# A graph network in four layers on one core: two running sums ordered by drains in place of semaphores, and the edge coefficients made four times instead of 52

### What does this kernel compute?

```python
# x: (6250, 64) f32; src, dst, edge types: (106250,) i32
def L0(feat, weight, src, dst, etypes):        # 16 relations, weight (16, 64, 64)
    h = feat[src]
    for r in range(16):
        m = m + where(etypes == r, 1.0, 0.0)[:, None] * (h @ weight[r])
    return segment_sum(m, dst, num_segments=6250)

def L3(feat, W, coeff, h_bias, loop_weight, src, dst, etypes):   # coeff (8, 2), W (2, 64, 64)
    msg = coeff[etypes][:, :, None] * feat[src][:, None, :]
    agg = segment_sum(msg, dst, num_segments=6250)               # (6250, 2, 64)
    h = agg.reshape(6250, 128) @ W.reshape(128, 64)
    return h + h_bias + feat @ loop_weight

x = layernorm(x + L0(x, ...)); x = layernorm(x + L1(x, ...))     # L1: cosine attention
x = layernorm(x + L2(x, ...)); x = layernorm(x + L3(x, ...))     # L2: attention with 6 heads
```

### What does the change do?

In both running sums each step has a `drain` on DVE ahead of it where it waited on the semaphore of the step before. The semaphores `lin0` and `lin3` are raised only where another engine waits for them (at chunk ends; in the first layer also at a chunk's first column). In the fourth layer the two coefficients of each edge are made for 208 columns (13 chunks) at once, at the chunks 0, 13, 26 and 39, in four PSUM banks, with drains between the three operations; the multiplication by them stays one for each chunk, and alone raises `m3`.

```diff
--- before.py
+++ after.py
@@ -480,8 +480,18 @@
         NBUF = 4
         GB = arena(13200, NBUF, CH * D)
 
-        def lin_at(c, j):
-            return 16 * c + j
+        HALF = CH // 2 - 1
+
+        def ends_at(c, j):
+
+            return j == CH - 1 or (c == NCH - 1 and j == HALF)
+
+        def lin0_at(c, j):
+
+            return 2 * c if j == 0 else 2 * c + 1 + (c == NCH - 1 and j > HALF)
+
+        def lin3_at(c, j):
+            return c + 1 + (c == NCH - 1 and j > HALF)
 
         def ring0(c):
 
@@ -493,7 +503,7 @@
             buf = ring0(c)
             if c >= N0:
                 e.wait_ge(S[f"s_{b}"], 16 * (c // N0))
-                e.wait_ge(S["lin0"], lin_at(c - N0 + 1, 0))
+                e.wait_ge(S["lin0"], lin0_at(c - N0 + 1, 0))
             for j in range(CH):
                 gather(buf[:, j, :], tab, idx[:, c * CH + j:c * CH + j + 1],
                        "late" if c == NCH - 1 and j >= CH // 2 else f"g_{b}")
@@ -510,15 +520,17 @@
                 if c == NCH - 1 and j == CH // 2:
                     e.wait_ge(S["late"], 16 * CH // 2)
                 if c or j > 1:
-                    e.wait_ge(S["lin0"], lin_at(c, j) - 1)
-                v.scalar_tensor_tensor(out=buf[:, j, :], in0=buf[:, j - 1, :] if j else prev[:, CH - 1, :],
-                                       scalar=gf[:, c * CH + j:c * CH + j + 1], in1=buf[:, j, :],
-                                       op0=ALU.mult, op1=ALU.add).then_inc(S["lin0"], 1)
+                    v.drain()
+                m = v.scalar_tensor_tensor(out=buf[:, j, :], in0=buf[:, j - 1, :] if j else prev[:, CH - 1, :],
+                                           scalar=gf[:, c * CH + j:c * CH + j + 1], in1=buf[:, j, :],
+                                           op0=ALU.mult, op1=ALU.add)
+                if j == 0 or ends_at(c, j):
+                    m.then_inc(S["lin0"], 1)
 
         def linear_chunk_y(e, st, c):
             n = CH // 2 if c == NCH - 1 else CH
             for j in range(0, CH, n):
-                e.wait_ge(S["lin0"], lin_at(c, j + n - 1))
+                e.wait_ge(S["lin0"], lin0_at(c, j + n - 1))
                 load(e, columns_view(st, c * CH + j, n), ring0(c)[:, j:j + n, :].rearrange("p j d -> p (j d)"), f"s_{c % N0}")
 
         Tl0 = ring0(NCH - 1)[:, CH - 1, :]
@@ -1538,10 +1550,15 @@
 
         S3 = arena(0, 3, CH * NBS * D)
         E8 = arena(6200, NC).bitcast(I32)
-        OH3 = PS[0][:, 64:64 + CH * R3].rearrange("p (j r) -> p j r", r=R3)
-        rel = PS[0][:, 32:32 + R3]
-        PR3 = arena(7200, NBS, CH * R3)
-        CW3 = PS[0][:, 0:NBS * CH].rearrange("p (b j) -> p b j", b=NBS)
+        QC = NC // 4
+        OH3 = arena(17400, QC, R3)
+        rel = PS[2][:, 256:256 + R3]
+        PR3 = arena(19100, NBS, QC * R3)
+
+        def cw3(q):
+
+            return PS[(0, 1, 5, 6)[q]][:, 0:NBS * QC].rearrange("p (b j) -> p b j", b=NBS)
+
         cov = co[:].rearrange("p (r b) -> p b r", b=NBS)
         Tl3 = S3[:, (NCH - 1) % 3, :][:, (CH - 1) * NBS * D:CH * NBS * D]
         xtl = arena(8000, 2, 512)
@@ -1554,7 +1571,7 @@
             b = c % NBUF
             buf = GB[:, b, :].rearrange("p (j d) -> p j d", j=CH)
             if c >= NBUF:
-                e.wait_ge(S["m3"], 4 * (c - NBUF + 1))
+                e.wait_ge(S["m3"], c - NBUF + 1)
             for j in range(CH):
                 gather(buf[:, j, :], xt3, Si[:, c * CH + j:c * CH + j + 1],
                        "late" if c == NCH - 1 and j >= CH // 2 else f"g_{b}")
@@ -1563,12 +1580,17 @@
             b = c % NBUF
             buf = GB[:, b, :].rearrange("p (j d) -> p j d", j=CH)
             cur, prv = s3v(c), s3v(c - 1)
-            m3c.then(lambda: v.tensor_tensor(OH3, bc(E8[:, c * CH:(c + 1) * CH].unsqueeze(2), [P, CH, R3]),
-                                             bc(rel.unsqueeze(1), [P, CH, R3]), ALU.is_equal))
-            m3c.then(lambda: v.tensor_tensor(PR3.rearrange("p b (j r) -> p b j r", r=R3),
-                                             bc(OH3.unsqueeze(1), [P, NBS, CH, R3]),
-                                             bc(cov.unsqueeze(2), [P, NBS, CH, R3]), ALU.mult))
-            m3c.then(lambda: v.reduce_sum(CW3, PR3.rearrange("p b (j r) -> p b j r", r=R3), AX))
+            q, at = divmod(c * CH, QC)
+            if at == 0:
+                v.drain()
+                v.tensor_tensor(OH3, bc(E8[:, q * QC:(q + 1) * QC].unsqueeze(2), [P, QC, R3]),
+                                bc(rel.unsqueeze(1), [P, QC, R3]), ALU.is_equal)
+                v.drain()
+                v.tensor_tensor(PR3.rearrange("p b (j r) -> p b j r", r=R3), bc(OH3.unsqueeze(1), [P, NBS, QC, R3]),
+                                bc(cov.unsqueeze(2), [P, NBS, QC, R3]), ALU.mult)
+                v.drain()
+                v.reduce_sum(cw3(q), PR3.rearrange("p b (j r) -> p b j r", r=R3), AX)
+            v.drain()
             n = CH // 2 if c == NCH - 1 else CH
             e.wait_ge(S[f"g_{b}"], gathered_before(3, b) + 16 * CH * (c // NBUF + 1) - 16 * (CH - n))
             if c >= 3:
@@ -1576,24 +1598,24 @@
             for k in range(0, CH, n):
                 if k:
                     e.wait_ge(S["late"], 16 * CH)
-                m3c.then(lambda: v.tensor_tensor(cur[:, k:k + n, :].rearrange("p j (b d) -> p j b d", b=NBS),
-                                                 bc(buf[:, k:k + n, :].unsqueeze(2), [P, n, NBS, D]),
-                                                 bc(CW3[:, :, k:k + n].rearrange("p b j -> p j b").unsqueeze(3), [P, n, NBS, D]),
-                                                 ALU.mult))
-                e.wait_ge(S["m3"], 4 * (c + 1) + (k > 0))
+                v.tensor_tensor(cur[:, k:k + n, :].rearrange("p j (b d) -> p j b d", b=NBS),
+                                bc(buf[:, k:k + n, :].unsqueeze(2), [P, n, NBS, D]),
+                                bc(cw3(q)[:, :, at + k:at + k + n].rearrange("p b j -> p j b").unsqueeze(3), [P, n, NBS, D]),
+                                ALU.mult).then_inc(S["m3"], 1)
                 for j in range(k, k + n):
                     if c == 0 and j == 0:
                         continue
-                    if c or j > 1:
-                        e.wait_ge(S["lin3"], lin_at(c, j) - 1)
-                    v.scalar_tensor_tensor(out=cur[:, j, :], in0=cur[:, j - 1, :] if j else prv[:, CH - 1, :],
-                                           scalar=gf[:, c * CH + j:c * CH + j + 1], in1=cur[:, j, :],
-                                           op0=ALU.mult, op1=ALU.add).then_inc(S["lin3"], 1)
+                    v.drain()
+                    m = v.scalar_tensor_tensor(out=cur[:, j, :], in0=cur[:, j - 1, :] if j else prv[:, CH - 1, :],
+                                               scalar=gf[:, c * CH + j:c * CH + j + 1], in1=cur[:, j, :],
+                                               op0=ALU.mult, op1=ALU.add)
+                    if ends_at(c, j):
+                        m.then_inc(S["lin3"], 1)
 
         def basis_chunk_y(e, c):
             n = CH // 2 if c == NCH - 1 else CH
             for j in range(0, CH, n):
-                e.wait_ge(S["lin3"], lin_at(c, j + n - 1))
+                e.wait_ge(S["lin3"], lin3_at(c, j + n - 1))
                 load(e, columns_view(s3, c * CH + j, n), s3v(c)[:, j:j + n, :].rearrange("p j d -> p (j d)"), f"s_{c % 3}")
 
 
@@ -1655,7 +1677,7 @@
 
         def last3_t(e):
 
-            e.wait_ge(S["lin3"], NC - 1)
+            e.wait_ge(S["lin3"], lin3_at(NCH - 1, CH - 1))
             t.transpose(PS[2][:, 0:P], Tl3, ident[:]).then_inc(S["pmd"], 1)
             e.wait_ge(S["ata"], 1)
             t.matmul(PS[2][:, P:P + D], TT3, WB[:], start=True, stop=True).then_inc(S["pmd"], 1)
@@ -1939,7 +1961,7 @@
         vc = Chain(None, S["v"])
         n0c, n1c, n3c = Chain(None, S["n0"]), Chain(None, S["n1"]), Chain(None, S["n3"])
         rc, xc = Chain(None, S["f0v"]), Chain(None, S["f1v"])
-        wvc, fc, tuc, m3c = Chain(None, S["wv"]), Chain(None, S["fin"]), Chain(None, S["tu"]), Chain(None, S["m3"])
+        wvc, fc, tuc = Chain(None, S["wv"]), Chain(None, S["fin"]), Chain(None, S["tu"])
 
         def twin_v(e, i):
 
@@ -1963,7 +1985,7 @@
 
         @block.vector
         def _(e):
-            for c in (vc, rc, xc, n0c, n1c, n3c, wvc, fc, tuc, m3c):
+            for c in (vc, rc, xc, n0c, n1c, n3c, wvc, fc, tuc):
                 c.e = e
             v.memset(ones[:], 1.0).then_inc(S["init"], 1)
             v.memset(W0[0:D, R0 * D:], 0.0).then_inc(S["init"], 1)
@@ -2051,7 +2073,7 @@
                     node_rows_v(e, vc, 0)
                 linear_chunk_v(e, c)
             vc.hold()
-            e.wait_ge(S["lin0"], NC - 1)
+            e.wait_ge(S["lin0"], lin0_at(NCH - 1, CH - 1))
             for q in range(NG):
                 carried_v(e, TL0, q, Tl0)
             for q in range(NG):
```

### What did one profiled run look like?

How to read it: one execution, slowest core, us unless ns; L and a number is a source line. 1 busy time by engine, 2 the same in 40 slices (tenths; PEclk the granted TensorE clock), 3 DMA queues, 4 the chain that set the end, 5 groups by cost and what they waited for, 6 DMA issues and landing times.

```text
span 6085.7 us, 31273 instructions
## 1 busy us (share of the span) xinstructions
PE 1616.6 (27%) x6525; PEld 799.1 (13%) x6525; DVE 2856.3 (47%) x7339; ACT 1117.9 (18%) x3417; POOL 3510.7 (58%) x3637
## 2 busy tenths in 40 slices
PE   4631110000000000002476666666664401000002
PEld 1431110000000000001122222222222301000001
DVE  2354544134354445553255555555557633443435
ACT  1100000000000000001155555555555400000000
POOL 5356666746666666664644455444452575676664
PEclk7865555555555555555688888888887555555555
DMA  4312222221222222221133334333334221222222
GB/s 138 109 55 71 71 63 72 67 93 46 48 72 65 65 64 71 67 69 38 48 114 132 130 137 141 141 137 133 129 138 149 62 61 55 71 80 65 78 61 75
DMA packets 185111, 529.64 MB, mean 87 GB/s; under 512 B 70374, under 2 KB 74586, under 8 KB 168520
## 3 DMA queue, kind: packets, MB, share of 16 engines
q1 hardware_dynamic: 64952, 395.51, 17.3%
q0 software_dynamic: 117728, 129.84, 9.7%
q10 hardware_dynamic: 2224, 2.13, 0.1%
HBM read 185.57 MB, written 341.47 MB: 87 GB/s over the span
## 4 chain that ended last, share of the span: by engine, by line
DVE 28%; another core or an unknown queue 17%; issue 11%; PE 10%; ACT 6%; POOL 2%; DMA 1%; DVEq 0%; POOLq 0%; ACTq 0%
DVE AR L1589 11%; PE ps L1150 6%; DVE ps L778 6%; ACT AR L1296 3%; PE ps L1166 3%; DVE AR L847 2%; POOL AR L190 2%; ACT AR L1157 2%; DVE AR L1579 1%; DVE AR L800 1%; DVE AR L797 1%; DVE AR L835 1%; DVE ps L1571 1%; PE ps L1135 1%
## 5 line engine op out<-in xcount | busy, mean ns | idle before, releaser
L190 POOL DMA_INDIRECT AR<-xt,Si x2496 | 2397.1, 960 | 1649.8 <-issue 745.4
L190 POOL DMA_INDIRECT AR<-y,R x752 | 716.4, 953 | 492.2 <-issue 226.5
L1310 DVE SCALAR_TENSOR_TENSOR AR<-AR,gf 128x390 f32<-128x390 f32 x780 | 486.7, 624 | 620.7 <-issue 388.8
L1150 PE MATMUL ps<-AR,WLR 128*128 128x512 f32 x1248 | 710.6, 698 | 103.0 <-issue 72.3
L1589 DVE SCALAR_TENSOR_TENSOR AR<-AR,gf 128x128 f32<-128x128 f32 x831 | 294.9, 355 | 480.6 <-DVE AR L1589 384.1
L1296 ACT ACTIVATE AR<-AR 128x64 f32<-128x64 f32 x1664 | 509.2, 359 | 0.0
L1157 ACT ACTIVATE AR<-ps 128x512 f32<-128x512 f32 x624 | 376.0, 603 | 130.1 <-remote 54.4
L948 PE MATMUL ps<-AR,ones 128*128 128x384 f32 (+1 forms) x6 | 3.7, 759 | 1421.0 <-DVE AR L909 1421.0
L778 DVE SCALAR_TENSOR_TENSOR ps<-ps,gf,AR 128x64 f32<-128x64 f32 x831 | 242.5, 292 | 290.4 <-remote 151.3
L514 DVE SCALAR_TENSOR_TENSOR AR<-AR,gf 128x64 f32<-128x64 f32 x831 | 237.6, 286 | 263.7 <-DVE AR L514 170.3
L190 POOL DMA_INDIRECT AR<-s,endi x196 | 215.5, 1100 | 185.1 <-issue 111.7
(11 more groups left out here) (308 smaller groups left out, 3009.9 us busy)
## 6 DMA issues: line engine op xcount, KB each, us to landing
s<-AR SPq DMA_DIRECT2D x52, 3168.0 KB
AR<-xd SPq DMA_DIRECT2D x104, 512.0 KB
s<-AR SPq DMA_DIRECT2D x51, 1024.0 KB
AR<-xt,Si POOLq DMA_INDIRECT x2496
s<-AR SPq DMA_DIRECT2D x52, 528.0 KB
s<-AR SPq DMA_DIRECT2D x53, 512.0 KB
xd<-AR SPq DMA_DIRECT2D x52, 512.0 KB
y<-AR SPq DMA_DIRECT2D x24, 1024.0 KB
```

The costliest lines, as they stand in the source:

```text
L190: g.indirect_dma_start(out=o, out_offset=None, in_=table, in_offset=bass.IndirectOffsetOnAxis(ap=idx, axis=0)).then_inc(S[sem], 16)
L1150: t.matmul(PS[2 + k % 3][:], WLR[:, ch * P:(ch + 1) * P], XT2[:, u % 6, :], start=True, stop=True).then_inc(S["pm"], 1)
L1310: m = v.scalar_tensor_tensor(out=Sv[:, j, 0:HW], in0=Sv[:, j - 1, 0:HW], scalar=gf[:, c * CH + j:c * CH + j + 1], in1=Sv[:, j, 0:HW], op0= ...
```

### What were the times without the change?

| what | value |
|---|---|
| time, median of 3 runs | 6094.53 us (6052.88 to 6097.18) |
| the profiled execution, its own time | 6087.48 us |
| its span | 6085.7 us |
| POOL busy | 3510.7 us (58%) |
| DVE busy | 2856.3 us (47%), 7339 instructions |
| PE busy | 1616.6 us (27%) |
| ACT busy | 1117.9 us (18%) |
| running sum of the first layer (L514), first and last start | 273.5 to 1368.1 us |
| running sum of the fourth layer (L1589), first and last start | 4825.5 to 6000.6 us |
| chain that ended last | DVE 28%, another core or an unknown queue 17%, issue 11%, PE 10% |

### What was predicted before the run?

In the fourth layer DVE, by waits on itself, was taken to hold POOL, whose gathers would bound the layer after the change. 6094.5 - 75 (fourth layer) - 10 (first layer) gave about 6010 us, range 5930 to 6125 us.

### Did it help?

Run time went up by 0.92%.

| | before | after |
|---|---|---|
| time, median of 10 runs each | 6079.58 us | 6135.49 us (6125.65 to 6142.62) |
| ratio | | 1.0092, 95% interval 1.0077 to 1.0108 |
| span of the profiled execution | 6085.7 us | 6121.5 us |
| DVE instructions that the page counts, busy | 7339, 2856.3 us | 7195, 2836.8 us |
| instructions in the trace, all engines | 31273 | 32746 |

What follows compares the result with a forecast made beforehand.

Steps and rivals of the forecast that it cites:

- A drain need not travel through a semaphore, so I take a step at 0.4 to 0.7 us: Fourth layer's running sum on DVE: steps of 1.39 us fall to 0.4 to 0.7, a chunk to 9 to 14 us.
- Most of the 112.8 us comes back; I count 75: Fourth layer: bound by gathers after the change, POOL's 112.8 us wait for the multiplication mostly returns, 75 us gained.
- 10 us of gain: First layer: of POOL's 170.5 us wait for the running sum, 10 us gained; drains don't cure DVE's pauses.
- the rival: DVE's 1.39 us beat is its instruction rate; drains add instructions, near 6200 us; slower by over 1% given 0.17.

### Why was the prediction wrong?

It forecast 6010 us, with a range of 5930 to 6125 us: 1.1% under the 6079.58 us that the kernel before took beside it. The kernel took 6135.49 us, 0.92% slower.

**The main cause.** The kernel is slower because each step of the first layer's running sum now costs DVE two instructions where it cost one. Before, the wait was part of the step's own instruction; the drain is one of its own. The place is the part of the first layer where DVE makes the histogram beside the running sum (chunks 5 to 31): with 1046 instructions of DVE in place of 641 it went from 601.1 to 662.9 us in the two profiles, and 25.2 us came back behind it, so the layer ended 35.7 us later and the span grew by 35.8 us. Two kernels of a later series, where the kernel before took 6226 us, show it. With the drains in the first layer alone the kernel was slower by 0.31% (0.12 to 0.50%) and that part took 675.3 us, where it took 621.6 to 628.9 us with semaphores. With the semaphores kept and one more wait, long satisfied, ahead of each of those steps, that part took 672.6 us and the kernel was slower by 0.29% (0.12 to 0.46%). Both hold 1046 instructions of DVE in that part and no other change is common to them, so the added instruction is enough, and the drain's own work is not needed. In all eight kernels of the series the part took 621.6 to 628.9 us with 641 instructions (four kernels) and 669.7 to 676.6 us with 1046 (four kernels).

What the 61.8 us are made of, from the two traces: DVE's idle time ahead of the steps grew by 36.0 us (17.2 to 53.2). Of it the fast step, grown from 0.321 to 0.359 us, makes about 16 us, and 14 slow steps (1.40 us), where there was none, about 15 us. The idle time ahead of the histogram's compare, which waits for PE, grew by 22.4 us (275.7 to 298.1): 18 of its 50 waits were of 3 to 6 us where 2 had been, beside a long one of 14 to 27 us that both kernels have about once in two chunks. In the later series the first part is as large and the second smaller: 52 to 57 us ahead of the steps with the added instruction and 14 to 20 us without, and 306 to 313 us ahead of the compare where it was 299 to 304 us. Why the histogram's waits grew was not isolated.

**"A drain need not travel through a semaphore, so I take a step at 0.4 to 0.7 us": wrong, and this is the step that failed.** The idle time of 1.04 us ahead of a slow step was read as the travel of DVE's own semaphore. With drains the slow step took 1.40 us as before (0.35 us of the step, 0.71 us of the drain, 0.35 us of "issue"). In such a stretch DVE goes by a beat of 0.70 us, and the chunk lengths of four kernels can be counted in it:

| fourth layer | a slow chunk | in beats of 0.70 us | DVE instructions in it |
|---|---|---|---|
| coefficients by chunk, semaphores (before) | 28.0 us | 40 | 22, and 18 waits on DVE's last result |
| coefficients by quarter, drains (after) | 25.2 us | 36 | 35 |
| coefficients by quarter, semaphores | 23.8 us | 34 | 19, and 15 or 16 such waits |
| coefficients by chunk, drains | 29.4 us | 42 | 41 |

By this count a wait on the result just made costs a beat, and so does a drain. Exchanging one for the other gains nothing there. In a fast stretch a step of either running sum takes 0.038 us more with the drain than with the wait. The Trainium skill, "Vector Engine (DVE) Microarchitecture Reference", section "Instruction fetch and dispatch (NX sequencer)", says that the sequencer issues an instruction's semaphore wait before it reads the opcode, with the wait in the instruction's own bytes; the trace agrees: with 22 recorded instructions in a slow chunk, the 16 steps' waits had none of their own.

**"Most of the 112.8 us comes back; I count 75": nothing came back, although slow chunks did get shorter (28.0 to 25.2 us).** The 112.8 us are what GpSimd (POOL) waited for DVE's multiplication in the fourth layer, which frees a buffer of gathered rows. That wait was 115.0 us after, and 110.4, 107.3 and 98.2 us in the three kernels whose slow chunks took 25.2, 29.4 and 23.8 us; the layer took 1175.1 us before and 1178.7, 1184.5, 1185.5 and 1180.3 us in these. With the 48 rounds of coefficients gone, their 76.8 us of idle time went too, but the idle time ahead of the multiplication rose from 76.2 to 159.5 us. The slow beat comes with GpSimd's unbroken row of gathers: with three of four gathers left out, 15 steps were slow instead of 432 and the layer took 568.9 us. And it often ends after GpSimd has been made to pause. POOL's timeline of the kernel before, at the end of a slow stretch:

```profile
5671.81 0.94 POOL L190 DMA_INDIRECT AR<-xt,Si  x1 [0.30 <-issue]
5680.13 0.95 POOL L190 DMA_INDIRECT AR<-xt,Si  x1 [7.38 <-DVE AR L1579]
```

This is the fourth such pause in a row (7.6, 8.1, 8.1 and 7.4 us), and from 5679.9 us on DVE's steps are fast for 33 us, in which it catches up and GpSimd need not wait. Many fast stretches of these kernels began behind such pauses, but not all: after, the one that began at 5122 us had none of over 2 us in the 100 us ahead of it. A kernel with short slow chunks pauses GpSimd for less each time (4.0 us with chunks of 23.8 us, 5.3 with 25.2, 8.1 with 28.0 and 9.6 with 29.4) and has fewer chunks of under 13 us: of the 51 distances between chunks, 7 were so short with 23.8 us chunks, 7 and 9 with 25.2, 12 before and 15 with 29.4. So the layer paid 98 to 115 us of GpSimd's pauses in every version. That the pauses themselves end the slow beat is argued from the traces and not shown; only the tie to the gathers was tested, and not whether it lies in GpSimd's instructions or in their packets.

**For the first layer 10 us of gain were counted: it lost 35.7 us.** The pauses of DVE ahead of the histogram's compare (one of 21.79 us before) were rightly taken for something that drains don't cure: 21.69 us after. But the price of a second instruction for each step was not put in the sum. It stood only in the rival.

**The rival (a drain is one more instruction for each step, the slow beat is a rate of instructions, pauses come more often, 6200 us) was nearer, with the wrong size and half the mechanism.** The beat stayed, and the cost is that of the added instruction. But the beat is not DVE's own rate, it rules only part of the steps (427 of 831 in the fourth layer after, 167 in the first), and the loss was made in the first layer, mostly where steps were fast: 6200 us was too high.

**What came back behind the histogram.** It was not the drains: with drains only there (from chunk 32 on) that part took 364.7 us, while it took 338.4 us in the kernel with the extra waits, which has none of them there. GpSimd gets ahead of DVE while DVE is late. At chunk 32 it had issued the gathers of 38.4 chunks after and 37.4 before; one chunk of gathers, 20 us, is then already done. This accounts for most of the 25.2 us, and is read from the traces.

**What stays open.** Why waits ahead of the histogram's compare grew, and what ties DVE's slow beat to the gathers. The whole change was 0.92% slower in the first comparison and 0.35% (0.24 to 0.47%) in the later series, where the kernel before took 6226.7 us; why they differ is not known. The profiled executions of the first differ by 35.8 us and the medians by 55.9 us. The 35.8 us arise in the first layer, as told above; the other 20 us are in no profile.

### What carries over to other kernels?

Count the instructions of a serial chain and where its waits sit: a semaphore wait can ride on its instruction, while a drain is an instruction of its own (0.038 us a step more than the wait here in a fast stretch, and no less than the wait, one beat of 0.70 us, in a slow one). Idle time of one even length ahead of every step (1.04 us behind a 0.35 us operation) is no proof of a semaphore's travel; see whether the same step elsewhere in the trace goes without it, and what another engine does in both places. And a shorter chunk on one engine need not shorten the layer: here four lengths of DVE's slow chunk, from 23.8 to 29.4 us, left it at 1175 to 1186 us, and only fewer gathers made it shorter.

### What did the runs show of the hardware that was not expected?

- While GpSimd issued indirect DMAs without pause (one each 1.25 us), DVE often went by a beat of 0.70 us; the commonest slow chunks took 34, 36, 40 or 42 beats to within 0.1 us. With a quarter of the gathers nearly all of it was gone. What ties the two was not found. Most of GpSimd's own gathers kept their 0.95 us; in some stretches they took 1.09 us and came one each 1.40 us, two beats (34 of the fourth layer's gathers before and 61 after took that long).
- Waits of other engines end late in the same places. ACT's copy ahead of the loop product (L1613 before) started after 49.77 us of idle time, though PE's transposes that it waits for had ended 38.9 us earlier. After, ACT had such gaps of 49.75 and 49.77 us in a row. DVE waited for this chain 23.5 us before and 83.1 us after (L1653), within nearly the same length of the layer (1175.1 and 1178.7 us).

The timeline of the kernel before shows it:

```profile
5088.33 1.11 PE L1605 MATMUL ps<-ident,X 128*128 128x128 f32 x4
...
5128.29 0.64 ACT L1613 COPY AR<-ps 128x384 f32<-128x384 f32 x2 [49.77 <-issue]
```

- One more wait that was satisfied long ago cost more in a fast chain than a drain: a step of the first layer took 0.388 us with it and 0.359 us with a drain, against 0.321 us with the wait on the instruction alone. The part beside the histogram was as long with either (672.6 and 675.3 us).
- Instructions come on DMA queues of their own: 57 packets and 0.93 MB on q8, 16 KB each, and 150 packets and 1.23 MB on q14, 8 KB each, in the kernel before. The Trainium skill, "Runtime: NRT & Kernel Launch", section "Instruction fetch mechanics", states blocks of 16 KiB (256 instructions), fetched while the current one executes, and that the cost of crossing a block's boundary is mostly hidden. The trace agrees in size for q8 and shows packets of half that for q14, which may be two to a block. Whether the fetch is what slows DVE to its beat is shown by no run here.
